# Four slots instead of two for the weight chunks of three matmul stages

**Profile.** How to read it: one execution, slowest core, us unless ns; L and a number is a source line. 1 busy time by engine, 2 the same in 40 slices (tenths; PEclk the granted TensorE clock), 3 DMA queues, 4 the chain that set the end, 5 groups by cost and what they waited for, 6 DMA issues and landing times. The chain is left out here.

```text
span 11107.8 us, 56713 instructions; the slowest of 8 cores (10990.8 to 11107.8 us)
## 1 busy us (share of the span) xinstructions
PE 3575.3 (32%) x11852; PEld 1362.1 (12%) x11852; DVE 4116.7 (37%) x7718; ACT 575.1 (5%) x705; POOL 166.4 (1%) x308
## 2 busy tenths in 40 slices
PE   0013222333014444444300443344334433433144
PEld 0001111111001111111100111211221121112011
DVE  8532223323951111111376224422442243234622
ACT  0110000101000000000002000100100010001000
POOL 0000000000000000000000000000000000000000
PEclk9996666666556556556555555566556555555556
DMA  5112222222643333333341331043013302420123
GB/s 194 71 35 57 58 58 58 60 58 58 234 142 78 75 77 76 78 74 77 98 161 66 91 87 25 7 93 88 2 32 89 70 1 51 93 46 1 61 63 88
DMA packets 1740824, 813.13 MB, mean 73 GB/s; under 512 B 1245506, under 2 KB 1704386, under 8 KB 1716674
## 3 DMA queue, kind: packets, MB, share of 16 engines
q1 hardware_dynamic: 1518660, 465.47, 18.3%
q0 software_dynamic: 29440, 226.51, 5.9%
q10 hardware_dynamic: 192384, 117.53, 3.5%
HBM read 489.96 MB, written 50.33 MB: 49 GB/s over the span
## 5 line engine op out<-in xcount | busy, mean ns | idle before, releaser
L1076 PE MATMUL atp<-atwvq,atxs 128*128 128x512 bf16 x2560 | 1087.0, 601 | 1270.5 <-DMA atwvq<-atwt 1270.5
L807 PE MATMUL f2p<-f2wq,f2xb 128*128 128x512 bf16 x2048 | 897.0, 618 | 1275.6 <-DMA f2wq<-f2wt 1253.7
L552 PE MATMUL f1p<-f1wq,xqf1T 128*128 128x512 bf16 x2048 | 497.0, 399 | 1437.9 <-ACT f1h L50 1319.0
L50 DVE TENSOR_SCALAR f2as<-f2wb,wsc 128x512 bf16<-128x512 f32 x256 | 124.4, 486 | 1726.1 <-DMA f2wb<-w 1725.5
L50 DVE TENSOR_SCALAR atas<-atwv,wsc 128x512 bf16<-128x512 f32 x320 | 155.5, 486 | 1398.5 <-DMA atwvq<-atwt 1364.1
L50 DVE TENSOR_SCALAR f1as<-f1wb,wsc 128x512 bf16<-128x512 f32 x256 | 124.4, 486 | 1283.6 <-DMA f1wb<-w 1280.6
L1076 PEld LDWEIGHTS atp<-atwvq,atxs 128*128 128x128 bf16 x2560 | 321.4, 134 | 2034.2 <-issue 2012.4
L1170 PE MATMUL atr<-idb,atps 128*128 128x128 bf16 x1600 | 190.9, 308 | 961.6 <-ACT atps L50 961.6
L807 PEld LDWEIGHTS f2p<-f2wq,f2xb 128*128 128x128 bf16 x2048 | 264.5, 138 | 1909.6 <-issue 1908.3
L50 ACT ACT_TABLE_LOAD x89 | 114.2, 1283 | 6722.0 <-DVE a2sq L50 2756.1
L552 PEld LDWEIGHTS f1p<-f1wq,xqf1T 128*128 128x128 bf16 x2048 | 197.7, 101 | 1772.0 <-issue 1579.7
(11 more groups left out here) (171 smaller groups left out, 3763.2 us busy)
## 6 DMA issues: line engine op xcount, KB each, us to landing
atwv<-w_qkv ACTq DMA_DIRECT2D x1280, 64.0 KB, 2.4
pw1wb<-w POOLq DMA_DIRECT2D x64, 1024.0 KB, 5.2
f1wb<-w SPq DMA_DIRECT2D x1024, 64.0 KB, 2.1
pw2wb<-w POOLq DMA_DIRECT2D x16, 4096.0 KB, 15.2
f2wb<-w SPq DMA_DIRECT2D x1024, 64.0 KB, 2.1
pwqwb<-w_qkv POOLq DMA_DIRECT2D x48, 1024.0 KB, 5.2
atwvq<-atwt SPq DMA_TRANSPOSE x1280, 2.6
f1wq<-f1wt SPq DMA_TRANSPOSE x1024, 2.3
```

The source lines that it names most:

```text
L50: inst = f(*a, **k)
L552: te.matmul(psl, xqf1T[:, cc * NOWN + i * P: cc * NOWN + (i + 1) * P], wq[:, ((o % 2) * CC + cc) * 512: ((o % 2) * CC + cc + 1) * 512], st ...
L807: mi = te.matmul(pp[:, i * 512:(i + 1) * 512], xb[:, (k % 2) * NOWN + i * P: (k % 2) * NOWN + (i + 1) * P], wq[:, (k % 2) * 512: (k % 2 + ...
L1076: mi = te.matmul(pqv[:, (mt - t0) * 512: (mt - t0 + 1) * 512], xsl[:, (k % 2) * NOWN + (mt - t0) * P: (k % 2) * NOWN + (mt - t0 + 1) * P], ...
```

**Timings so far.**

| what | value |
|---|---|
| median of 3 runs | 11104.67 us (11099.7 to 11125.97) |
| the profiled execution's own time | 11109.35 us |
| span of its slowest core | 11107.8 us |
| TensorE matmul busy | 3575.3 us (32%) |
| VectorE busy | 4116.7 us (37%) |
| ScalarE busy | 575.1 us (5%) |
| span of the 8 cores | 10990.8 to 11107.8 us |
| granted TensorE clock, by core | 0.611 to 0.615 |

**Computes.**

```python
xn = _layernorm(x, axis=-1)                          # x: (4, 2048, 2048) f32
x = x + attn(xn, w_qkv, w_proj) + ffn(xn, w1, b1, w2, b2)

# every weight is made ternary: clip(round(w / mean|w|), -1, 1) * mean|w|
# every activation is rounded to 8-bit integer levels, by row
def attn(x, w_qkv, w_proj):
    q, k, v = _bitlinear(x, w_qkv)                   # 16 heads of 128
    a = softmax(causal(q @ k.T * SCALE))
    return _bitlinear(a @ v, w_proj)
def ffn(x, w1, b1, w2, b2):                          # w1: (8192, 2048), w2: (2048, 8192)
    h = gelu(_bitlinear(_layer_norm(x), w1, b1))
    return _bitlinear(_layer_norm(h), w2, b2)
```

**Patch.** The slots of loaded, ternary and (in `phase_f2` and `phase_att`) transposed weights and of the transposed activations go from two to four, with a semaphore for each slot; every wait for a slot looks back four chunks instead of two. `wq` of `phase_f1`, which holds two whole slabs, stays. In `phase_att` the scratch that the row maximum's instruction writes, `atsc` (f32), is dropped, and the instruction writes into `xsl` (bf16). `phase_qp` stays with two slots.

```diff
@@ phase_f1
-            wb = t("f1wb", [P, 2 * 512], F32)
-            wt = t("f1wt", [P, 2 * 512], BF16)
+            wb = t("f1wb", [P, 4 * 512], F32)
+            wt = t("f1wt", [P, 4 * 512], BF16)
...
-                        wtrans(s, wq, ((o % 2) * CC + cc) * 512, wt,
-                               k3 % 2, tq[k3 % 2])
-                        if k3 + 2 < NK3:
-                            o2, c2 = divmod(k3 + 2, CC)
-                            wload(s, wb, k3 % 2, w1, o2 * 512, c2 * P,
-                                  ld[k3 % 2])
+                               k3 % 4, tq[k3 % 4])
+                        if k3 + 4 < NK3:
+                            o2, c2 = divmod(k3 + 4, CC)
+                            wload(s, wb, k3 % 4, w1, o2 * 512, c2 * P,
+                                  ld[k3 % 4])
...
-                                if k3 >= 2:
-                                    v.wait_ge(tq[k3 % 2].h,
-                                              tq[k3 % 2].val(64 * (k3 // 2)))
+                                if k3 >= 4:
+                                    v.wait_ge(tq[k3 % 4].h,
+                                              tq[k3 % 4].val(64 * (k3 // 4)))
@@ phase_f2
-            wq = t("f2wq", [P, 2 * 512], BF16)
+            wq = t("f2wq", [P, 4 * 512], BF16)
             asc = t("f2as", [P, 512], BF16)
-            xb = t("f2xb", [P, 2 * NOWN], BF16)
+            xb = t("f2xb", [P, 4 * NOWN], BF16)
...
-                        if k >= 2:
-                            s.wait_ge(mm.h, mm.val(mmv(k - 2)))
+                        if k >= 4:
+                            s.wait_ge(mm.h, mm.val(mmv(k - 4)))
@@ phase_att
-            xsl = t("atxs", [P, 2 * NOWN], BF16)
-            wvb = t("atwv", [P, 2 * 512], F32)
-            wvt = t("atwt", [P, 2 * 512], BF16)
-            wvq = t("atwvq", [P, 2 * 512], BF16)
+            xsl = t("atxs", [P, 4 * NOWN], BF16)
+            wvb = t("atwv", [P, 4 * 512], F32)
+            wvt = t("atwt", [P, 4 * 512], BF16)
+            wvq = t("atwvq", [P, 4 * 512], BF16)
...
-            ssc = t("atsc", [P, 512], F32)
+            ssc = xsl
...
-                                if k >= 2:
-                                    s.wait_ge(mm.h, mm.val(k - 1))
+                                if k >= 4:
+                                    s.wait_ge(mm.h, mm.val(k - 3))
```

More of the change, by code:

```diff
@@ L474, in phase_f1 @@
             pp = S.enter_context(nc.psum_tensor("f1p", [P, 2 * 512], F32))
-            ld = [B.gsem("ldA"), B.gsem("ldB")]
-            tq = [B.gsem("tqA"), B.gsem("tqB")]
+            ld = [B.gsem(f"ld{q}") for q in range(4)]
+            tq = [B.gsem(f"tq{q}") for q in range(4)]
             so = [B.gsem(f"gso{q}") for q in range(4)]
@@ L488, in _ @@
                     b1l.inc(16)
-                    for k3 in range(min(2, NK3)):
+                    for k3 in range(min(4, NK3)):
                         o, cc = divmod(k3, CC)
-                        wload(s, wb, k3 % 2, w1, o * 512, cc * P, ld[k3 % 2])
+                        wload(s, wb, k3 % 4, w1, o * 512, cc * P, ld[k3 % 4])
                     for k3 in range(NK3):
@@ L526, in _ @@
                                 k3 = o * CC + cc
-                                v.wait_ge(ld[k3 % 2].h,
-                                          ld[k3 % 2].val(64 * (k3 // 2 + 1)))
-                                if k3 >= 2:
-                                    v.wait_ge(tq[k3 % 2].h,
-                                              tq[k3 % 2].val(64 * (k3 // 2)))
+                                v.wait_ge(ld[k3 % 4].h,
+                                          ld[k3 % 4].val(64 * (k3 // 4 + 1)))
+                                if k3 >= 4:
+                                    v.wait_ge(tq[k3 % 4].h,
+                                              tq[k3 % 4].val(64 * (k3 // 4)))
                                 tern3(T,
-                                      wb[:, (k3 % 2) * 512:(k3 % 2 + 1) * 512],
-                                      wt[:, (k3 % 2) * 512:(k3 % 2 + 1) * 512],
+                                      wb[:, (k3 % 4) * 512:(k3 % 4 + 1) * 512],
+                                      wt[:, (k3 % 4) * 512:(k3 % 4 + 1) * 512],
                                       asc[:, :], 1)
@@ L541, in _ @@
                     te.wait_ge(b1l.h, b1l.val(16))
+                    assert CC % 4 == 0
                     for o in range(OSL):
-                        ke, ko = o * CC + CC - 2, o * CC + CC - 1
-                        te.wait_ge(tq[0].h, tq[0].val(64 * (ke // 2 + 1)))
-                        te.wait_ge(tq[1].h, tq[1].val(64 * (ko // 2 + 1)))
+                        for sl in range(4):
+                            klast = o * CC + CC - 4 + sl
+                            te.wait_ge(tq[sl].h,
+                                       tq[sl].val(64 * (klast // 4 + 1)))
                         for i in range(NT):
@@ L725, in phase_f2 @@
             t = lambda n, sh, d: S.enter_context(nc.sbuf_tensor(n, sh, d))
-            wb = t("f2wb", [P, 2 * 512], F32)
-            wt = t("f2wt", [P, 2 * 512], BF16)
-            wq = t("f2wq", [P, 2 * 512], BF16)
+            wb = t("f2wb", [P, 4 * 512], F32)
+            wt = t("f2wt", [P, 4 * 512], BF16)
+            wq = t("f2wq", [P, 4 * 512], BF16)
             asc = t("f2as", [P, 512], BF16)
-            xb = t("f2xb", [P, 2 * NOWN], BF16)
+            xb = t("f2xb", [P, 4 * NOWN], BF16)
             b2s = t("b2s", [1, C], F32)
             pp = S.enter_context(nc.psum_tensor("f2p", [P, 8 * 512], F32))
-            ld = [B.gsem("ldA"), B.gsem("ldB")]
-            tq = [B.gsem("tqA"), B.gsem("tqB")]
-            xl = [B.gsem("xlA"), B.gsem("xlB")]
+            ld = [B.gsem(f"ld{q}") for q in range(4)]
+            tq = [B.gsem(f"tq{q}") for q in range(4)]
+            xl = [B.gsem(f"xl{q}") for q in range(4)]
             mm = B.gsem("mm")
@@ L744, in _ @@
                     b2l.inc(16)
-                    for k in range(min(2, NCH)):
+                    for k in range(min(4, NCH)):
                         o, fc = divmod(k, FC)
-                        wload(s, wb, k % 2, w2, o * 512, fc * P, ld[k % 2])
+                        wload(s, wb, k % 4, w2, o * 512, fc * P, ld[k % 4])
                     for k in range(NCH):
                         o, fc = divmod(k, FC)
-                        if k >= 2:
-                            s.wait_ge(mm.h, mm.val(mmv(k - 2)))
+                        if k >= 4:
+                            s.wait_ge(mm.h, mm.val(mmv(k - 4)))
                         s.dma_start(
-                            out=xb[:, (k % 2) * NOWN:(k % 2 + 1) * NOWN],
+                            out=xb[:, (k % 4) * NOWN:(k % 4 + 1) * NOWN],
                             in_=xqh_d[0:NOWN, fc * P:(fc + 1) * P],
-                            transpose=True).then_inc(xl[k % 2].h, 16)
-                        xl[k % 2].inc(16)
+                            transpose=True).then_inc(xl[k % 4].h, 16)
+                        xl[k % 4].inc(16)
                         s.wait_ge(vts, vbase + vt_tern_plan[k])
[L758 to L762, removed]
+                        wtrans(s, wq, (k % 4) * 512, wt, k % 4, tq[k % 4])
+                        if k + 4 < NCH:
+                            o2, f2c = divmod(k + 4, FC)
+                            wload(s, wb, k % 4, w2, o2 * 512, f2c * P,
+                                  ld[k % 4])
                 @block.vector
@@ L781, in _ @@
                                 assert T.n == vbase + vt_evac_plan[o - 1]
-                            v.wait_ge(ld[k % 2].h,
-                                      ld[k % 2].val(64 * (k // 2 + 1)))
-                            if k >= 2:
[L785 to L788, removed]
+                            v.wait_ge(ld[k % 4].h,
+                                      ld[k % 4].val(64 * (k // 4 + 1)))
+                            if k >= 4:
+                                v.wait_ge(tq[k % 4].h,
+                                          tq[k % 4].val(64 * (k // 4)))
+                            tern3(T, wb[:, (k % 4) * 512:(k % 4 + 1) * 512],
+                                  wt[:, (k % 4) * 512:(k % 4 + 1) * 512],
                                   asc[:, :], 3)
@@ L801, in _ @@
                             k = o * FC + fc
[L802 to L805, removed]
+                            te.wait_ge(tq[k % 4].h,
+                                       tq[k % 4].val(64 * (k // 4 + 1)))
+                            te.wait_ge(xl[k % 4].h,
+                                       xl[k % 4].val(16 * (k // 4 + 1)))
                             for i in range(NT):
                                 mi = te.matmul(pp[:, i * 512:(i + 1) * 512],
[L808 to L811, removed]
+                                               xb[:, (k % 4) * NOWN + i * P:
+                                                  (k % 4) * NOWN + (i + 1) * P],
+                                               wq[:, (k % 4) * 512:
```

(54 more changed lines are left out.)

**Outcome.** New time over old: 0.983, so faster.

The kernel after takes 10917.46 us in the median of 8 runs (10904.93 to 10934.54), the kernel before 11103.74 us (8 runs, 11099.7 to 11125.97): 186.3 us less, ratio 0.983, 95% interval 0.9819 to 0.9841. The forecast was 10905 us.

What follows compares the result with a forecast made beforehand. SyncE's queue, issuing transfers one behind another, was taken to bound the weight stages. 11104.7 us less 185 and 15, plus about 4 for loads issued ahead, gave 10910, less a little tail: 10905 us, range 10860 to 10990.

Steps and rivals of the forecast that it cites:

- The queue's issuing bounds the stages, and depth doesn't change the steady pace: Weight stages: SyncE's queue issues transfers one behind another; deeper buffers leave the first feed-forward stage at 7.06 us a chunk.
- One slot is worth one chunk of issues at each boundary: First feed-forward stage: two slots more give the queue 2 x 7.06 = 14.1 us to issue, covering a 13.0 us stop.
- The stop comes from the statistics standing ahead of the ternarization: First feed-forward stage, slab boundaries: VectorE does an older slab's statistics before ternarizing; stops sum to 186.8 us, 15 times.
- The reserve that VectorE leaves behind is what counts: First feed-forward stage: with four slots VectorE finishes a slab two chunks earlier against the queue, leaving 14.1 us to issue.
- The first stage gives 185 us: First feed-forward stage: nearly all of the 186.8 us of slab-boundary stops goes, 185 us.
- Four us more for the loads issued ahead, and a little less at the first stage's tail: Sixteen loads instead of eight ahead of two stages add about 4 us; the first stage's tail takes a little off 10910 us.
- The second stage gives 15 us: Second feed-forward stage: of three queue waits for matmuls, 28.8 us in all, an estimated half, 15 us, goes.
- The sum: Whole kernel: 11104.7 - 185 - 15 + about 4 = 10910 us, less a little at the first stage's tail: 10905 us.
- Attention's 240.8 us of stops stay: Attention's projections: at pass boundaries ternarization stands behind the eviction, which waits for the last matmuls; 240.8 us stay whatever the depth.
- The maximum's scratch in bf16 costs nothing: Attention's row maximum: its scratch becomes bf16 and its instructions should not change.
- The way to the other side: Slower issues (3%, 190 us) and 448 slower bf16 maximum passes (45 us) would end at 11140 us; slower had chance 0.02.

**Why the prediction was right.**

The main cause of the outcome: in the first feed-forward stage VectorE does about 22 us of statistics ahead of the first ternarization of a slab (16 chunks of weights), and with two slots SyncE's queue, which issues the loads and transposes of the weights there, ran out of ternary chunks behind it. It stood 12.5 to 15.0 us at each of 14 slab boundaries, 186.8 us with the 1.7 us at the stage's start. (The prediction spread the sum over 15 boundaries.) Four slots let it issue two more chunks, 14.1 us, and the stops are gone (0.7 us left on the slowest core). With four slots in that stage alone the kernel took 175.8 us less (ratio 0.9842), of 186.3 us for the whole change. Figures of single stages below are of core 6 in one profiled execution of each kernel.

Point by point:

- *The queue's issuing bounds the stages, and depth doesn't change the steady pace.* Right. An undisturbed chunk of the first stage takes 7.06 us before and after. With the loads of the second stage issued by ScalarE's queue, two slots, the chunk fell from 8.40 to 6.44 us and the kernel to 10616.5 us, 483 us less. The Trainium skill, "DMA: Bandwidth & Descriptors", section "Issuing engines are not separate DMA queues", says that issuing from several engines saves only the sequencer's time, "which is usually small relative to the DMA itself". The first half agrees with this case: the chunk lost 1.96 us, and the issue of its four loads had taken 2.00 us. The second does not: a transpose of 128 x 128 elements keeps the queue 1.23 us of the 2.3 us from the start of its issue to its landing (medians), and the issue times of a chunk add up to nearly its whole period.
- *One slot is worth one chunk of issues at each boundary.* Right: with two, three and four slots in this stage the waits are 186.8, 75.7 and 0 us and the kernel takes 11101.5, 10996.0 and 10925.7 us. The third slot took 7.3 to 7.8 us off each boundary, where a chunk's issues take 7.06 us.
- *The stop comes from the statistics standing ahead of the ternarization.* Right, and shown without any change of depth: with two slots, and each tile's statistics put behind one chunk of a slab instead of eight tiles in one piece ahead of it, the kernel took 10921.3 us, 180.3 us less.
- *The reserve that VectorE leaves behind is what counts.* Right as far as it was tested: with four slots for the loaded weights and two for the ternary ones the kernel took only 32.8 us less. The reserve is counted in chunks that are ready for the queue, and those are the ternary ones. That four ternary slots would be of no use with two slots for the loads follows from the program, where the load for chunk k+2 is issued behind the transposes of chunk k; it was not run.
- *The first stage gives 185 us.* Slightly too much. From the kernel's start to the stage's last transpose core 6 took 176.2 us less (2710.3 to 2534.1 us). The traces show two reasons. The 186.8 us of waits that the sum began with are a high value of one core: cores 0, 2 and 4 of the same execution show 181.1 to 182.7 us, and core 6 in the two kernels that left this stage as it was 179.6 and 180.5 us. And the queue's issues in this stage add up to 1796 us after against 1787 us before (1791 us with four slots in this stage alone), since some more of them run long.
- *Four us more for the loads issued ahead, and a little less at the first stage's tail.* The first is no cost: the loads are issued earlier, not added. The first transposes of the stage start 3.4 us later, and the stage has two chunks' loads, some 4 us (an estimate, 2 x 2.00 us), less to issue behind them. The tail was worth more than the some 4 us put down: the queue's wait for TensorE at the stage's end fell from 56.3 to 46.5 us.
- *The second stage gives 15 us.* About right, and at the upper end. From first to last transpose it lost 19.6 us, of which 13.9 us are waits (28.8 to 14.9 us) and some 4 us, by the same estimate, are loads that only moved ahead of the first transpose and save nothing. Kernels with two slots there differ among themselves by 8 us in this stretch. With the change in the second stage and attention alone the whole kernel moved by 10.4 us, ratio 0.9991 (0.9981 to 1.0), which the times alone don't tell from zero.
- *The sum.* It forecast 199.7 us less and the slowest core took 186.3 us less. The single cores' medians lie 179 to 196 us apart, so of the 12.5 us between forecast and measured time a few are the terms above, and the rest can't be told from the spread of the slowest of eight cores.
- *Attention's 240.8 us of stops stay.* Right: 239.9 us. Four of the 20 waits, 5.1 to 5.8 us each, are the starts of the four groups, where no eviction stands; the other 16 are the pass boundaries, 10.7 to 11.8 us for three in each group and some 20 us for the fourth. At a pass boundary the ternarization stands behind an eviction that needs the last chunk's matmuls, which need that chunk's transposes. It is a cycle through the queue itself, and in this order of work no reserve can be built ahead of it. An eviction moved behind the next pass's first ternarizations, as the second feed-forward stage has it, was not run. Timelines of the kernel after, core 6, SyncE's queue and then VectorE (`atxs` is the transposed activations, `atwvq` the transposed weights, `atktm<-atp` the eviction):

```profile
6179.65 1.24 SPq L996 DMA_TRANSPOSE atxs<-xqa_d  x1
6192.36 4.92 SPq L353 DMA_TRANSPOSE atwvq<-atwt  x4
```

```profile
6184.32 6.25 DVE L50 CAST atktm<-atp 128x512 bf16<-128x512 f32 x8 [28.41 <-PE atp L1078]
6190.67 0.49 DVE L50 TENSOR_SCALAR atas<-atwv,wsc 128x512 bf16<-128x512 f32 x1
```

  The queue stands from 6180.89 to 6192.36 us, 11.5 us, and starts with the first ternary chunk behind the eviction. VectorE idles 28.4 us before the eviction (in brackets; 15.9 us at such a boundary in the kernel before): it is further ahead than with two slots, and it gains nothing, since all that it waits for is still to come from the queue.
- *The maximum's scratch in bf16 costs nothing.* Right: 448 passes of 629 ns in the mean before and after.
- *The way to the other side*, issues that slow down with more outstanding transfers and a slower maximum, did not happen in that size: the transposes' median in the first stage goes from 1230 to 1232 ns, and the sum of all issues of that stage from 1787 to 1796 us, 0.5% where that way assumed 3%. The difference is mostly single issues that run long, as they do in every kernel (four loads in 3.25 us instead of 2.00 us); what delays those was not looked into.

**What to carry to other kernels.**

In this kernel deeper buffers paid only where a stage that runs at its bound is cut off now and then by something that can be overtaken. Count the stops in the waits of the engine or queue that sets the pace, and compare the longest with what one slot more is worth there. Then look at what stands ahead of the producer: if it is other work that needn't come in one piece, spreading it did the same as the buffers; if it is work that needs the consumer's last result, as the eviction here, depth did nothing as long as that work stood ahead of the first chunk. And where a queue's issues fill the period, moving some of them to an idle queue can be worth more than both: 483 us here, in the second stage, against 186 us.

**What the runs showed of the hardware.**

Issuing a transposing transfer cost SyncE's queue 1.23 us (median) for 128 x 128 elements of 2 bytes, and 1.17 us in the second stage and 1.24 us in attention (medians) for 1024 x 128 of them, so the size hardly counts; a plain load of 64 KB cost about 0.5 us (2.00 us for four). 1024 transposes in one stage are thus 1.26 ms of one queue's time, although the 16 DMA engines are only 23% busy in the first and 35% in the second feed-forward stage of the kernel before. When ScalarE's queue issued the loads, a chunk of the second stage fell from 8.40 to 6.44 us. I had expected 6.45 us from attention, where the loads already go that way. The kernel gained 483 us of the 495 us expected, and the SyncE queue's waits for matmuls in that stage rose from 28.8 to 46.5 us.

The landing time of a transposing transfer (2.3 us in the median) counts from the start of its issue, and so holds that issue's 1.23 us: in the kernel with four load and two ternary slots VectorE started 1.3 us behind the end of the issues whose landing it waited for.
